# Second layer's linear attention: the end of a batch placed between the next batch's channels

## The diff under test

The last three gatherings of a batch, its division, output product and gate move into the next batch's channels: on TensorE the gatherings follow channels 0 to 2 and the output product channel 4; on VectorE the division follows scan 2 and the gate scan 4. The next batch's transposes and projections and this batch's Y move to channels 4 to 7. Spreading has a ring of two banks of its own; Y and S share one bank; the feed-forward's hidden products have two, and are issued with channels 0 to 3. `v_hi`, `v_lo` are doubled and `kv` has four buffers. The first and last batches are peeled out of the loop, and a few setup semaphores are merged, some of them in the third layer's mixture.

```diff
-    VE, Y, S = 0, HD, HD + 1
+    Y, S = 0, 1
...
-        (x_hi, x_lo), (v_hi, v_lo) = halves("x", [P, N]), halves("v", [P, N])
+        x_hi, x_lo = halves("x", [P, N])
+        v_hi, v_lo = pair("v_hi", [P, N], F32R), pair("v_lo", [P, N], F32R)
...
-        kv, sums, z = ([sb(f"{name}{i}", [P, N]) for i in range(n)] for name, n in (("kv", 3), ("sums", DEEP), ("z", DEEP)))
+        kv, sums, z = ([sb(f"{name}{i}", [P, N]) for i in range(n)] for name, n in (("kv", DEEP), ("sums", DEEP), ("z", DEEP)))
...
-        to_act, to_dve, qkv, summed = Ring(sem, "to_act", bank[0:1], F), Ring(sem, "to_dve", bank[1:5], HD + 2), \
-            Ring(sem, "qkv", bank[5:7], 4), Ring(sem, "summed", bank[7:8], 1)
+        to_act, products, spread_v, qkv, summed = Ring(sem, "to_act", bank[0:2], F), Ring(sem, "products", bank[2:3], 2), \
+            Ring(sem, "spread_v", bank[3:5], HD), Ring(sem, "qkv", bank[5:7], 4), Ring(sem, "summed", bank[7:8], 1)
...
+        def run(eng, first, body, end):
+
+            first()
+            body("first", 0, 0)
+            with eng.Fori(0, NB // 2 - 1, 1) as two:
+                body("middle", 2 * two + 1, 1)
+                body("middle", 2 * two + 2, 0)
+            body("last", NB - 1, 1)
+            end()
...
-            def project(nb, npar):
+            def project(nb, npar, jobs=((K, 1), (V, 2), (Q, 0))):
...
-            def body(b, par, more):
-                def add_up(e):
-                    pe.wait_ge(z_ready, b * HD + (e + 1))
-                    if e == 0:
-                        pe.wait_ge(summed.free, summed.job(b, par, 0)[1])
-                    pe.matmul(summed.banks[0][:, :], gather[:, e, :], z[e % DEEP][:, :],
-                              start=(e == 0), stop=(e == HD - 1)).then_inc(summed_step, 1)
-
-                pe.wait_ge(qkv.free, qkv.drained(b, V))
-                for e in range(HD):
-                    bank, turn = to_dve.job(b, par, VE + e)
-                    pe.wait_ge(to_dve.free, turn)
-                    pe.matmul(bank[:, :], spread_e[:, e, :], v_hi[:, :], start=True, stop=False)
-                    pe.matmul(bank[:, :], spread_e[:, e, :], v_lo[:, :], start=False, stop=True).then_inc(to_dve.full, 1)
-                    if e % 2 == 1:
-                        f = e // 2
-                        bank, turn = to_act.job(b, par, f)
-                        pe.wait_ge(to_act.free, turn)
-                        split_product(bank[:, :], w1_hi[:, f * P:(f + 1) * P], w1_lo[:, f * P:(f + 1) * P]).then_inc(to_act.full, 1)
-                    if e >= LAG:
-                        add_up(e - LAG)
-                if more:
-                    turn_x(b + 1, 1 - par)
-                add_up(HD - LAG)
-                bank, turn = to_dve.job(b, par, Y)
-                pe.wait_ge(to_dve.free, turn)
-                pe.wait_ge(to_act.free, to_act.drained(b, F - 1))
-                for t in range(T):
-                    for f in range(F):
-                        last = pe.matmul(bank[:, t * P:(t + 1) * P], hT[:, f, t * P:(t + 1) * P], k.w2[:, f, :],
-                                         start=(f == 0), stop=(f == F - 1))
-                last.then_inc(to_dve.full, 1)
-                for e in range(HD - LAG + 1, HD):
-                    add_up(e)
-                if more:
-                    project(b + 1, 1 - par)
-                bank, turn = to_dve.job(b, par, S)
+            def add_up(b, par, e):
+                pe.wait_ge(z_ready, b * HD + (e + 1))
+                if e == 0:
+                    pe.wait_ge(summed.free, summed.job(b, par, 0)[1])
+                pe.matmul(summed.banks[0][:, :], gather[:, e, :], z[e % DEEP][:, :],
+                          start=(e == 0), stop=(e == HD - 1)).then_inc(summed_step, 1)
+
+            def attend(b, par):
+                bank, turn = products.job(b, par, S)
                 pe.wait_ge(summed.free, summed.drained(b, 0))
-                pe.wait_ge(to_dve.free, turn)
+                pe.wait_ge(products.free, turn)
                 for t in range(T):
                     last = pe.matmul(bank[:, t * P:(t + 1) * P], oT[:, t * P:(t + 1) * P], k.wT[:, PROJ1, :],
                                      start=True, stop=True)
-                last.then_inc(to_dve.full, 1)
-
-            pipelined(pe, first, body)
+                last.then_inc(products.full, 1)
+
+            def body(kind, b, par):
+                pe.wait_ge(qkv.free, qkv.drained(b, V))
+                for e in range(HD):
+                    bank, turn = spread_v.job(b, par, e)
+                    pe.wait_ge(spread_v.free, turn)
+                    pe.matmul(bank[:, :], spread_e[:, e, :], v_hi[par][:, :], start=True, stop=False)
+                    pe.matmul(bank[:, :], spread_e[:, e, :], v_lo[par][:, :], start=False, stop=True).then_inc(spread_v.full, 1)
+                    if e < F:
+                        bank, turn = to_act.job(b, par, e)
+                        pe.wait_ge(to_act.free, turn)
+                        split_product(bank[:, :], w1_hi[:, e * P:(e + 1) * P], w1_lo[:, e * P:(e + 1) * P]).then_inc(to_act.full, 1)
+                    if kind != "first" and e < LAG:
+                        add_up(b - 1, 1 - par, HD - LAG + e)
+                    if kind != "first" and e == 4:
+                        attend(b - 1, 1 - par)
+                    if e >= LAG:
+                        add_up(b, par, e - LAG)
+                    if kind != "last" and e == 4:
+                        turn_x(b + 1, 1 - par)
+                    if e == 5:
+                        bank, turn = products.job(b, par, Y)
+                        pe.wait_ge(products.free, turn)
+                        pe.wait_ge(to_act.free, to_act.drained(b, F - 1))
+                        for t in range(T):
+                            for f in range(F):
+                                last = pe.matmul(bank[:, t * P:(t + 1) * P], hT[:, f, t * P:(t + 1) * P], k.w2[:, f, :],
+                                                 start=(f == 0), stop=(f == F - 1))
+                        last.then_inc(products.full, 1)
+                    if kind != "last" and e >= 6:
+                        project(b + 1, 1 - par, ((K, 1), (V, 2)) if e == 6 else ((Q, 0),))
+
+            def end():
+                for e in range(HD - LAG, HD):
+                    add_up(NB - 1, 1, e)
+                attend(NB - 1, 1)
+
+            run(pe, first, body, end)
...
-            def body(b, par, more):
+                high(qkv, 0, 0, V, v_hi[0])
+
+            def body(kind, b, par):
                 for f in range(F):
                     bank, turn = to_act.job(b, par, f)
                     act.wait_ge(to_act.full, turn)
                     act.activation(hT[:, f, :], bank[:, :], ACT.Gelu, bias=k.col(V_B1 + f)).then_inc(to_act.free, 1)
-                if more:
+                if kind != "last":
                     high(qkv, b + 1, 1 - par, X, x_hi)
-                act.wait_ge(to_dve.free, to_dve.drained(b, Y))
+                    high(qkv, b + 1, 1 - par, V, v_hi[1 - par])
+                act.wait_ge(products.free, products.drained(b, Y))
                 act.activation(g[:, :, :], y[:, :, :], ACT.Silu).then_inc(g_ready, 1)
-                if more:
-                    high(qkv, b + 1, 1 - par, V, v_hi)
-
-            pipelined(act, first, body)
+
+            run(act, first, body, lambda: None)
...
-                    if more and e == 2:
+                    if kind != "last" and e == 1:
...
+            def divide(b, par):
+                bank, _ = summed.job(b, par, 0)
+                dve.wait_ge(summed_step, b * HD + (HD + DEEP))
+                dve.tensor_tensor(oT[:, :], bank[:, :], r_denom[:, :], ALU.mult).then_inc(summed.free, 1)
+
+            def add_in(b, par):
+                bank, turn = products.job(b, par, S)
                 chain.begin(b)
+                dve.wait_ge(products.full, turn)
+                dve.wait_ge(g_ready, b + 1)
+                dve.tensor_tensor(sg[:, :, :], bank[:, :].rearrange("p (t o) -> p t o", o=D), g[:, :, :], ALU.mult)\
+                   .then_inc(products.free, 1)
+                dve.wait_ge(products.free, products.drained(b, S))
+                chain.link(dve.tensor_tensor(x_of(b), x_of(b), sg[:, :, :], ALU.add))
+                chain.end()
+
+            def body(kind, b, par):
+                more = kind != "last"
 
                 def product(e):
-                    bank, turn = to_dve.job(b, par, VE + e)
-                    dve.wait_ge(to_dve.full, turn)
+                    bank, turn = spread_v.job(b, par, e)
+                    dve.wait_ge(spread_v.full, turn)
                     if e == 0:
                         dve.wait_ge(qkv.free, qkv.drained(b, K))
-                    if e >= 3:
-                        dve.wait_ge(sums_ready, b * HD + (e - 2))
-                    dve.tensor_tensor(kv[e % 3][:, :], bank[:, :], phi_k[par][:, :], ALU.mult).then_inc(to_dve.free, 1)
```

(136 more changed lines are left out.)

## What the kernel has to compute

```python
    def _L1_attn_ref(x, qkv_w, proj_w, alpha_log, beta_log):
        ...
        phi_q = jax.nn.relu(q) + EPS
        phi_k = jax.nn.relu(k) + EPS
        kv = jnp.einsum('bhnd,bhne->bhnde', phi_k, v)
        S = jnp.cumsum(kv, axis=2)
        out = jnp.einsum('bhnd,bhnde->bhne', phi_q, S)
        ...
        out = out / denom
        out = out.transpose(0, 2, 1, 3).reshape(b, n, c)
        return out @ proj_w.T
    def _L1_ffn_ref(x, w1, b1, w2, b2):
        ...
        h = jax.nn.gelu(jnp.einsum('bse,eh->bsh', x, w1) + b1, approximate=False)
        return jnp.einsum('bsh,he->bse', h, w2) + b2
    ...
    s = _L1_attn_ref(xn, L1_attn_qkv_w, L1_attn_proj_w, L1_attn_alpha_log, L1_attn_beta_log)
    g = _silu(_L1_ffn_ref(xn, L1_ffn_w1, L1_ffn_b1, L1_ffn_w2, L1_ffn_b2))
    x = x + s * g
```

## The kernel as it stood

| | |
|---|---|
| median of three runs | 2507.69 us |
| profiled execution | 2511.54 us, span 2509.8 us |
| mean granted TensorE clock | 0.942 of full speed |
| TensorE, VectorE, ScalarE, GpSimd busy over the span | 87%, 76%, 62%, 34% |
| from 345 to 520 us, inside this layer (six windows of 29 or 30 us) | VectorE busy 23.4 to 25.5 us, TensorE 22.8 to 24.1 us, GpSimd 12.0 us in each; clock 0.88 or 0.94 |

### Its profile

One profiled execution on the slowest core, in us unless ns is written; L12 is line 12 of the kernel. 1 busy time (PEld: TensorE's weight loads), 2 busy tenths in 40 slices (PEclk: granted clock), 3 DMA queues, 4 the chain that ended last, 5 costly groups with the idle time before them and its releaser, 6 DMA issues. The chain is left out here.

```text
span 2509.8 us, 42158 instructions
## 1 busy us (share of the span) xinstructions
PE 2187.9 (87%) x11340; PEld 1454.7 (58%) x11340; DVE 1896.6 (76%) x4319; ACT 1558.0 (62%) x3013; POOL 854.5 (34%) x748
## 2 busy tenths in 40 slices
PE   5889778777999989699989999999997588888878
PEld 3444445543333333388878877887886355656547
DVE  4778888877887788487788777768876677777756
ACT  2444322215777777578768867877886366666654
POOL 1222133340000000255565655546555233333331
PEclk8999998987999999899999999999998699999989
DMA  3000000000000000110010001000000000000001
GB/s 84 1 0 0 1 0 0 0 1 1 1 2 0 1 0 0 34 34 0 1 34 0 0 1 34 0 0 1 1 0 1 17 18 21 19 21 19 22 5 34
DMA packets 22491, 25.77 MB, mean 10 GB/s; under 512 B 4029, under 2 KB 12874, under 8 KB 22346
## 3 DMA queue, kind: packets, MB, share of 16 engines
q1 hardware_dynamic: 18314, 20.79, 3.1%
q10 hardware_dynamic: 4032, 3.38, 0.5%
HBM read 13.67 MB, written 2.10 MB: 6 GB/s over the span
## 5 line engine op out<-in xcount | busy, mean ns | idle before, releaser
L1442 ACT ACTIVATE a_probs<-a_bank 128x512 f32<-128x512 f32 (+3 forms) x1024 | 480.1, 521 | 178.2 <-PE a_bank L1257 84.4
L1963 ACT ACTIVATE moe_h<-moe_bank,moe_bias 128x512 f32<-128x512 f32 x512 | 344.7, 681 | 89.2 <-PE moe_bank L1871 88.8
L1639 DVE TENSOR_REDUCE a_maxima<-a_best_scores 128x2 f32<-128x1024 f32 x256 | 304.1, 1222 | 76.6 <-PE a_best_scores L1236 76.5
L2009 POOL TENSOR_TENSOR moe_h_lo<-moe_h,moe_h_hi 128x512 fp32r<-128x512 f32 x192 | 285.1, 1492 | 192.5 <-ACT moe_h_hi L1957 192.5
L2123 DVE TENSOR_TENSOR moe_h_lo<-moe_h,moe_h_hi 128x512 fp32r<-128x512 f32 x320 | 236.8, 757 | 144.4 <-ACT moe_h_hi L1957 144.4
L1957 ACT ACTIVATE moe_h_hi<-moe_h 128x512 fp32r<-128x512 f32 x512 | 307.4, 628 | 48.9 <-DVE moe_v L2173 48.9
L1635 DVE CUSTOM_DVE_ANT_0 a_best_scores<-a_best_scores,a_after_q 128x512 f32<-128x512 f32 (+3 forms) x512 | 240.0, 519 | 119.0 <-PE a_best_scores L1233 113.2
L1271 PE MATMUL a_bank<-a_probs,a_vaug 128*32 128x512 f32 (+3 forms) x2048 | 240.7, 543 | 9.7 <-ACT a_oT L1404 6.3
L128 POOL TENSOR_TENSOR all_ln_rstd<-all_ln_var,all_minus_half 128x4 f32<-128x4 f32 x74 | 75.8, 1025 | 458.9 <-DVE all_ln_var L117 454.5
L1869 PE MATMUL moe_bank<-moe_x_hi,moe_w_hi 128*128 128x512 f32 x512 | 212.4, 415 | 0.1
L1871 PE MATMUL moe_bank<-moe_x_hi,moe_w_lo 128*128 128x512 f32 x512 | 204.0, 399 | 0.0
(11 more groups left out here) (324 smaller groups left out, 4760.8 us busy)
## 6 DMA issues: line engine op xcount, KB each, us to landing
a_k_one<-a_k_st SPq DMA_DIRECT2D x128, 64.0 KB, 2.0
moe_w<-L_ffn_w SPq DMA_DIRECT2D x4, 1024.0 KB, 5.4
out<-all_x SPq DMA_DIRECT2D x8, 256.0 KB, 2.3
load_raw<-L_ffn_We SPq DMA_DIRECT2D x1, 512.0 KB
all_w<-L_ffn_w ACTq DMA_DIRECT2D x2, 256.0 KB
all_w_hidden<-L_attn_W_hidden ACTq DMA_DIRECT2D x1, 256.0 KB
load_raw<-L_attn_qkv_w SPq DMA_DIRECT2D x1, 192.0 KB
load_raw<-L_attn_W_qkv SPq DMA_DIRECT2D x1, 192.0 KB
```

Source lines behind the costliest of these rows:

```text
L1442: act.activation(probs[kt][:, h, weights(kt, rows(kt))], bank[:, rows(kt)], ACT.Exp, scale=SCALE)\
L1639: last = dve.tensor_reduce(maxima[ug % 2][:, qt, h0:h1 + 1, ROW_MAX], bank, AX_X, ALU.max)
L1963: act.activation(h[:, f, :], bank[:, :], ACT.Gelu, bias=bias[par][:, e * F + f:e * F + f + 1])\
L2009: pool.tensor_tensor(h_lo[e % 2][:, f, :], h[:, f, :], h_hi[e % 2][:, f, :].bitcast(F32), ALU.subtract)\
```

## Forecast, written ahead of the run

No engine was full: VectorE worked 23 to 25 of each batch's 30.3 us. Terms -5.1 - 2.1 + 6.8 gave about -0.4 per batch, -3 us over seven; against a possible +7, it chose 2509 us, 8 in 10 between 2490 and 2524.

## On the chip

Slower: a run takes 0.95% more time than it did.

The changed kernel is slower: a median of 2534.44 us in four runs (2525.13 to 2539.32) against 2509.56 us, a ratio of 1.0095 (95% interval 1.0073 to 1.0116). Its profiled execution took 2525.13 us, span 2523.4 us, the fastest of the four; a second profiled one, from a later measurement of the same kernel, has a span of 2537.7 us.

What follows compares the result with a forecast made beforehand.

Steps and rivals of the forecast that it cites:

- Removed waits, 5.1 us per batch: At the second layer's batch end, VectorE loses waits: 3.1 us for Y, about 2 for gathering, division and projections.
- Three of four slow scans become fast, 2.1 us per batch: VectorE scans starting while GpSimd multiplies took 1.92 us, others 1.22; three of about four slow ones would speed up.
- Channel 6 waits 2.9 us for Y, channel 7 2.1 us for the projections: VectorE idles 2.9 us as channel 6's spreading follows Y, 2.1 us as channel 7 follows key and value projections.
- Channel 5 waits 1 us or more, the rest 0.8: Channel 5 stands behind division, two gatherings, output product and transposes, 1 us or more; small new waits make 0.8.
- A slow chain behind the division would add 1 us per batch, +7 us: TensorE waits some 3.5 us for the division; gatherings slow after such a wait could add 1 us per batch, +7.
- Nothing outside the layer: The prediction's sum covered only this layer's batches; it had no term for later stages.
- The strongest way to the other side: New waits shorter than counted, TensorE running ahead of VectorE: up to 3 us less per batch, to 2485 us; faster 0.34.

## Afterwards

### Why the prediction was wrong

The forecast was no change: 2509 us, with a range up to 2524. The kernel became 25 us slower, 2534 us. The forecast had set new waits of VectorE against waits that go, and come out about even. The step that failed is the price of TensorE's lower clock behind TensorE's own waits: it was counted as 1 us per batch, behind one wait, and it cost 2.3 us per middle batch, behind two. Beside it, the slower addition to x (0.4 us per batch) was left out, and all that lies behind the layer was put at nothing, where the mixture took 4 to 12 us more.

The time itself has two causes.

**The main cause: in the second layer VectorE now waits for TensorE's queue, in the middle of every batch, longer than it waited before at its end.** TensorE does its jobs in the order written. The spreading of channel 6 stands behind Y, which itself waits for the previous batch's gate; the spreading of channel 7 stands behind the key and value projections, which wait for the low half of x. VectorE's waits ahead of its product with the keys (the first step of each channel) grew from 2.7 to 66.7 us in the layer; its other waits fell from about 41 to 8 us and its scans by 15 us, which does not make up for it, and the layer ended 15.4 and 16.0 us later in two profiles. With Y moved behind the spreading of channel 6 alone the kernel took 2514.87 us, with the projections moved behind that of channel 7 alone 2516.03, with both 2505.62, a little faster than the kernel before (ratio 0.998, 0.9963 to 0.9998). With either move alone the layer already ended earlier than before, by 7.8 and 3.5 us.

**The second cause: VectorE's program is twenty instructions longer, and the third layer's mixture, whose loops were not changed, then takes 4 to 12 us more in the profiles.** At each of two turns from one loop to the next VectorE waited 6.4 to 7.2 us with no releaser, where it had waited 1.6 us, and 2 us once more shortly behind. The kernel before with twenty fills of 0.3 us in all added to VectorE's program took 2519.81 us where the unpadded one took 2509.7 (1.0018 to 1.0056 times), and its mixture was 7.2 us longer. That the place of the loops in the program does this is argued from that run.

Point by point:

- *Removed waits, 5.1 us per batch.* Right: all of VectorE's waits in the old layer were about 43.5 us, 5.1 in a middle batch, where nearly all of them went; 5.6 us stay behind the last batch.
- *Three of four slow scans become fast, 2.1 us per batch.* Right: the scans fell from 101.2 to 86.1 us over eight batches, 1.9 per batch. A term was left out on the other side: the addition of the gate to x now meets GpSimd's product and takes 1112 ns in the mean instead of 692, 0.4 us per batch.
- *Channel 6 waits 2.9 us for Y, channel 7 2.1 us for the projections.* Right in place and near in size: 3.2 and 2.4 us.
- *Channel 5 waits 1 us or more, the rest 0.8.* Here the sum of the new waits failed. Channels 4 and 5 waited 2.0 us and channel 1 1.75, so that the new waits made 9.4 us per batch and not 6.8. The excess is TensorE at its lower clock. With matmuls that nobody reads put into its two longest waits, the granted clock in the layer rose from 0.91 to 0.98, these waits fell to 0.8 and 0.7 us, and the sum to 7.0 per batch, close to the 6.8 forecast. With what was measured the forecast's sum is -5.1 - 1.9 + 9.4 + 0.4, +2.8 us per batch instead of -0.4; the middle batches did become 2.6 us longer, 32.8 us ((536.64 - 339.69) / 6, by channel 1's product with the keys) against 30.3.
- *A slow chain behind the division would add 1 us per batch, +7 us*, of which the forecast took a part. This is the step that failed. The mechanism was right, but it was mis-sized: with the same unread matmuls a middle batch took 30.5 us instead of 32.8, 2.3 less, and the layer ended 11 us earlier. The kernel before had the same granted clock of 0.91 in this layer; what such matmuls would give there was not tried. The clock was counted for one wait only, that for the division. The wait of the query projection for the keys does it too:

```profile
435.77 0.50 PE L706 MATMUL l_bank<-l_x_hi,l_qkv_hi 128*128 128x512 f32 x1 [2.23 <-DVE l_phi_k L852]
...
438.48 1.89 PE L739 MATMUL l_bank<-l_z,l_gather 128*128 128x512 f32 x2
...
441.36 1.02 PE L739 MATMUL l_bank<-l_z,l_gather 128*128 128x512 f32 x2
```

```profile
436.50:440.50 4.00, 4.00 (x11) 2.52 (x10) 2.12 (x3) 1.26 (x2) 1.28 (x1) 0.57 0.00 0
440.50:445.50 5.00, 5.00 (x19) 3.14 (x17) 4.47 (x14) 1.38 (x2) 2.28 (x2) 1.00 0.00 0
```

  In this timeline of the changed kernel, and in two windows of it (the figure 0.57 and 1.00 is the granted clock), TensorE waits 2.23 us; from 436.5 to 440.5 us it is then mostly at 1.2 GHz, and one gathering takes 1.89 us where the next takes 1.02 at 2.4 GHz. Channel 1 stands behind that gathering and waits 2.34 us in this batch; with the unread matmuls it waits 0.7 us in every middle batch.
- *Nothing outside the layer.* No term of the sum stood for what the change does to later code; the mixture took 4.5 and 8.6 us more in the two profiles. The Trainium skill names a mechanism that would do this, in "Runtime: NRT & Kernel Launch", section "Instruction fetch mechanics": a taken branch to code outside the two pages held forces a fetch before the engine goes on. The trace agrees as far as it goes: the waits have no releaser, lie at the turns between loops, and come with twenty instructions; that they are such fetches no run shows.

The loss adds up from the layer's ends in the profiles: 4.3 us remain of it with the clock held up (557.5 against 553.2), 11 us are the lower clock (568.6 against 557.5), and the mixture adds 4.5 us in one profile and 8.6 in the other. In the second profile, whose span is 27.9 us above that of before, about 3 us are left, 1.6 in the third layer's attention and 1.7 in the last layer. That attention took 494.9 us in one profile of the changed kernel and 504.6 in the other, so a few us either way say nothing.

The strongest way to the other side was named as a faster kernel, with short new waits; it was the other sign that came. With Y and the projections moved behind the spreadings of channels 6 and 7, the second layer did become shorter, by 10.2 us; the mixture then took 4.4 us more than before, and the kernel gained 4.6 us in all.

### What to carry to other kernels

When a tail of work is moved between the steps of a loop, follow the in-order engine's list job by job: a long job that waits for a bank or for an operand holds every short one behind it, and the short one may be what another engine needs next. Putting Y and the projections behind one more spreading each was worth 29 us here (2534 to 2506). Price an idle stretch of TensorE with what can follow it at half the clock, for every such stretch, and after any edit look at waits without a releaser in stages that were not touched, since a few instructions more can move their loops.

### What the hardware showed that was not expected

- Twenty instructions more on VectorE, 0.3 us of work, cost 10 us; in the profile a stage that begins 500 us later was 7.2 us longer. The long wait runs into a load of weights: from 1291.0 to 1298.2 us in the changed kernel, queues with packets, MB and share of 16 engines:

```profile
q1 hardware_dynamic: 850, 1.71, 73.9%
q14 instruction: 1, 0.01, 0.3%
```

  One packet of instructions lies among 850 of weights. Before, the first wait was over at 1285.75 us, as that load began. That a fetch of instructions stands behind the weights, and so takes 6.7 us and not 1.6, is argued from these rows and not shown. That packet moved between 1296.0 and 1296.5 us, about 2 us ahead of the wait's end, and the short waits before also ended about 2 us behind such a packet. But before, the second wait, from 1288.5 to 1290.7 us, lies wholly in that load and took only 2.15 us, as its packet moved at its start (1288.5 to 1289.0 us); why the packet came late in the changed kernel stays open.
- Work that nobody reads made the program faster: 16 matmuls a batch in TensorE's waits took 11 us off the layer and 10 us off the kernel (2524.51 against 2534.44 us).
